# Two-way selective scans: the products with the chunk state split into 64x64 quarters of the array

### What is the reference?

```python
dA = jnp.transpose(dtc, (0, 1, 3, 2)) * A[None, None, :, None]
Acum = jnp.cumsum(dA, axis=-1)
diff = Acum[..., :, None] - Acum[..., None, :]
Lmat = jnp.where(tri, jnp.exp(diff), 0.0)
xdt = xc * dtc[..., None]
Y_diag = jnp.einsum('bcqhn,bcshn,bchqs,bcshp->bcqhp', Cc, Bc, Lmat, xdt)
decay_last = jnp.exp(Acum[..., -1:] - Acum)
states = jnp.einsum('bcqhn,bchq,bcqhp->bchpn', Bc, decay_last, xdt)
chunk_decay = jnp.exp(Acum[..., -1])
def step(S, inp):
    cd, st = inp
    return (cd[..., None, None] * S + st, S)
_, prev = jax.lax.scan(step, S0, ...)
Y_off = jnp.einsum('bcqhn,bchpn,bchq->bcqhp', Cc, prev, jnp.exp(Acum))
y = Y_diag + Y_off
```

### What was edited?

The values B and C are stored without zeros beside them (128x128 a unit, one load by DMA fewer a batch) and turned in one transpose instead of two. `from_state` and `to_state` are each one product over the whole 128x128 array with 384 columns before; after it, each is four products on 64x64 quarters with 192 columns (half of each head's channels), over two banks of PSUM. The scores become two quarters. The state is kept as [128, 2, 192], with the channel halves of one direction in the two halves of the partitions, so its decay needs a sum for each direction by itself (12 sums with masks a unit, not 9). The results of `from_state` and `to_state` lie in the same two banks, so `fade` also waits for `to_state`, and `from_state` for the state of the unit before.

```diff
-        masks = S.sb("masks", [128, 3 * 128 + SIDE])
-        later, upto, same = (masks[:, at * 128:(at + 1) * 128] for at in range(3))
-        seen = masks[:, 3 * 128:]
+        masks = S.sb("masks", [128, 4 * 128 + SIDE])
+        later, upto, forward, backward = (masks[:, at * 128:(at + 1) * 128] for at in range(4))
+        seen = masks[:, 4 * 128:]
         later_r = S.sb("later_r", [128, 128], F32R)
-        later_b, upto_b, same_b = (S.sb(n, [128, 128], BF16) for n in ("later_b", "upto_b", "same_b"))
+        later_b, upto_b, forward_b, backward_b = (S.sb(n, [128, 128], BF16) for n in ("later_b", "upto_b", "forward_b", "backward_b"))
...
-        bz = [S.sb2(f"bz{P}", [128, 2, 2, 2, NS], NBUF) for P in range(PAIRS)]
-        state, kept = S.sb2("state", [128, DI]), S.sb2("kept", [128, DI])
+        bz = [S.sb2(f"bz{P}", [128, 2, 2, NS], NBUF) for P in range(PAIRS)]
+        HP2 = HP // 2
+        HALF_DI = HEADS * HP2
...
+        state, kept = S.sb2("state", [128, 2, HALF_DI]), S.sb2("kept", [128, 2, HALF_DI])
...
+        xdt, toff = (S.sb2(n, [128, DI]) for n in ("xdt", "toff"))
+        xdd = S.sb2("xdd", [128, 2, HALF_DI])
...
+        bct = S.sb2("bct", [128, 2, 128], AHEAD)
+        UPTO, ALL, LATER = 0, 1, 3
+        ecum = S.sb2("ecum", [128, 3, HEADS], AHEAD)
...
+        os_ps = S.ps("os", [128, 2, 512])
+        off_ps, st_ps = os_ps[:, :, 0:HALF_DI], os_ps[:, :, HALF_DI:2 * HALF_DI]
...
+        CUM, TO_END, STEP, G = 128, 128 + LATER * HEADS, 128 + 4 * HEADS, 192
...
-        bct, ctc = S.sb2("bct", [128, 2, 128], AHEAD), S.sb2("ctc", [128, SIDE], AHEAD)
-        UPTO, ALL, LATER = range(3)
-        ecum = S.sb2("ecum", [128, 2, HEADS], AHEAD)
...
-        off_ps, st_ps = S.ps("off", [128, 512]), S.ps("st", [128, 512])
...
-        CUM, TO_END, STEP, G = 256, 256 + LATER * HEADS, 256 + 3 * HEADS, 320
...
-        N_LOADS = 7 * 16
+        N_LOADS = 6 * 16
...
-                for t in range(2):
-                    sp.dma_start(bz[P][s][there, :, t, 0], two_chunks(bc_dram, P, c)[:, :, values(P, t)]).then_inc(sem, 16)
+                sp.dma_start(bz[P][s][there].rearrange("p j t n -> p j (t n)"), two_chunks(bc_dram, P, c)[:, :, values(P)]).then_inc(sem, 16)
                 for j in range(2):
-                    both = chunk(bc_dram, P, c + j, 1)[:, (P + 2) * 2 * NS:(P + 3) * 2 * NS]
-                    sp.dma_start(bz[P][s][back, j, :, 1], both.rearrange("p (t n) -> p t n", t=2)).then_inc(sem, 16)
+                    sp.dma_start(bz[P][s][back, j].rearrange("p t n -> p (t n)"), chunk(bc_dram, P, c + j, 1)[:, values(P + 2)]).then_inc(sem, 16)
...
-                pool.tensor_tensor(heads(kept[P][:]), heads(state[P][:]), per_head(ecum[n % AHEAD][:, ALL], HP), ALU.mult).then_inc(kept_ready[P], 1)
+                both = lambda t: t[:].rearrange("p d (h c) -> p (d h) c", h=HEADS)
+                whole = ecum[n % AHEAD][:, ALL:ALL + 2].rearrange("p d h -> p (d h)").unsqueeze(2).to_broadcast([128, 2 * HEADS, HP2])
+                pool.tensor_tensor(both(kept[P]), both(state[P]), whole, ALU.mult).then_inc(kept_ready[P], 1)
...
-                    pe.transpose(misc_ps[P][:, t * 128:(t + 1) * 128], buffer(bz, n)[:, t].rearrange("p b n -> p (b n)"), ident[:])
-
-                for at, mask in ((UPTO, upto_b), (ALL, same_b), (LATER, later_b)):
+                pe.transpose(misc_ps[P][:, 0:128], buffer(bz, n).rearrange("p t n -> p (t n)"), ident[:])
+
+                for at, mask in ((UPTO, upto_b), (ALL, forward_b), (ALL + 1, backward_b), (LATER, later_b)):
...
-                pe.matmul(misc_ps[P][:, G:G + SIDE], bct[n % AHEAD][:, 0], ctc[n % AHEAD][:], start=True, stop=True).then_inc(g_ready[P], 1)
+                for d in range(2):
+                    ins = pe.matmul(misc_ps[P][part(d), G:G + SIDE], bct[n % AHEAD][part(d), d, part(d)], bct[n % AHEAD][part(d), 1 - d, d * HALF:d * HALF + SIDE], start=True, stop=True)
+                ins.then_inc(g_ready[P], 1)
...
             def from_state(n):
                 P, c = unit(n)
                 done(pe, s_ready, n - PAIRS)
                 done(pe, toff_ready, n - 1)
-                pe.matmul(off_ps[:, 0:DI], bct[n % AHEAD][:, 1], state[P][:], start=True, stop=True).then_inc(off_ready[P], 1)
+                done(pe, s_ready, n - 1)
+                for half, d in QUARTERS:
+                    ins = pe.matmul(off_ps[part(d), half], bct[n % AHEAD][part(half), 1 - half, part(d)], state[P][part(half), d], start=True, stop=True)
+                ins.then_inc(off_ready[P], 1)
 
             def to_state(n):
                 P, c = unit(n)
                 done(pe, xdd_ready, n)
-                done(pe, s_ready, n - 1)
-                pe.matmul(st_ps[:, 0:DI], buffer(bz, n)[:, 0].rearrange("p b n -> p (b n)"), xdd[P][:], start=True, stop=True).then_inc(st_ready[P], 1)
+                for d, half in QUARTERS:
+                    ins = pe.matmul(st_ps[part(half), d], buffer(bz, n)[part(d), 0], xdd[P][part(d), half], start=True, stop=True)
+                ins.then_inc(st_ready[P], 1)
...
+            QUARTERS = ((0, 0), (1, 1), (0, 1), (1, 0))
...
-                act.copy(bct[n % AHEAD][:].rearrange("p s n -> p (s n)"), misc_ps[P][:, 0:256])
-                act.copy(ctc[n % AHEAD][0:HALF], misc_ps[P][0:HALF, 128:128 + SIDE])
-                act.copy(ctc[n % AHEAD][HALF:128], misc_ps[P][HALF:128, 128 + HALF:128 + HALF + SIDE]).then_inc(bct_ready[P], 1)
+                act.copy(bct[n % AHEAD][:, 0], misc_ps[P][:, 0:128])
+                act.copy(bct[n % AHEAD][part(0), 1], misc_ps[P][part(1), 0:128])
+                act.copy(bct[n % AHEAD][part(1), 1, part(1)], misc_ps[P][part(0), part(1)]).then_inc(bct_ready[P], 1)
...
-                act.activation(ecum[n % AHEAD][:].rearrange("p s h -> p (s h)"), misc_ps[P][:, CUM:CUM + 2 * HEADS], ACT.Exp).then_inc(ecum_ready[P], 1)
+                act.activation(ecum[n % AHEAD][:].rearrange("p s h -> p (s h)"), misc_ps[P][:, CUM:CUM + 3 * HEADS], ACT.Exp).then_inc(ecum_ready[P], 1)
...
-                dve.tensor_tensor(heads(xdd[P][:]), heads(xdt[P][:]), per_head(misc_ps[P][:, TO_END:TO_END + HEADS], HP), ALU.mult).then_inc(xdd_ready[P], 1)
+                to_the_end = misc_ps[P][:, TO_END:TO_END + HEADS].unsqueeze(1).unsqueeze(3).to_broadcast([128, 2, HEADS, HP2])
+                dve.tensor_tensor(xdd[P][:].rearrange("p t (h c) -> p t h c", h=HEADS), halves(xdt[P]), to_the_end, ALU.mult).then_inc(xdd_ready[P], 1)
...
+                done(dve, st_ready, n)
                 done(dve, ecum_ready, n)
-                dve.tensor_tensor(heads(toff[P][:]), heads(off_ps[:, 0:DI]), per_head(ecum[n % AHEAD][:, UPTO], HP), ALU.mult).then_inc(toff_ready[P], 1)
+                so_far = ecum[n % AHEAD][:, UPTO].unsqueeze(1).unsqueeze(3).to_broadcast([128, 2, HEADS, HP2])
+                dve.tensor_tensor(halves(toff[P]), off_ps.rearrange("p t (h c) -> p t h c", h=HEADS), so_far, ALU.mult).then_inc(toff_ready[P], 1)
 
             def next_state(n):
                 P, c = unit(n)
                 done(dve, kept_ready, n)
                 done(dve, st_ready, n)
-                dve.tensor_tensor(state[P][:], st_ps[:, 0:DI], kept[P][:], ALU.add).then_inc(s_ready[P], 1)
+                dve.tensor_tensor(state[P][:], st_ps, kept[P][:], ALU.add).then_inc(s_ready[P], 1)
```

More of the change, by code:

```diff
@@ L1247, in scans @@
         UNITS = SIDE * PAIRS
-        masks = S.sb("masks", [128, 3 * 128 + SIDE])
-        later, upto, same = (masks[:, at * 128:(at + 1) * 128] for at in range(3))
-        seen = masks[:, 3 * 128:]
+        masks = S.sb("masks", [128, 4 * 128 + SIDE])
+        later, upto, forward, backward = (masks[:, at * 128:(at + 1) * 128] for at in range(4))
+        seen = masks[:, 4 * 128:]
         later_r = S.sb("later_r", [128, 128], F32R)
-        later_b, upto_b, same_b = (S.sb(n, [128, 128], BF16) for n in ("later_b", "upto_b", "same_b"))
+        later_b, upto_b, forward_b, backward_b = (S.sb(n, [128, 128], BF16) for n in ("later_b", "upto_b", "forward_b", "backward_b"))
         u = [S.sb2(f"u{P}", [128, 2, UW], NBUF) for P in range(PAIRS)]
-        bz = [S.sb2(f"bz{P}", [128, 2, 2, 2, NS], NBUF) for P in range(PAIRS)]
-        state, kept = S.sb2("state", [128, DI]), S.sb2("kept", [128, DI])
+        bz = [S.sb2(f"bz{P}", [128, 2, 2, NS], NBUF) for P in range(PAIRS)]
+        HP2 = HP // 2
+        HALF_DI = HEADS * HP2
+        state, kept = S.sb2("state", [128, 2, HALF_DI]), S.sb2("kept", [128, 2, HALF_DI])
         w_high, w_low = (S.sb2(n, [128, HEADS, SIDE], dtype=F32R) for n in ("w_high", "w_low"))
-        xdt, xdd, toff = (S.sb2(n, [128, DI]) for n in ("xdt", "xdd", "toff"))
+        xdt, toff = (S.sb2(n, [128, DI]) for n in ("xdt", "toff"))
+        xdd = S.sb2("xdd", [128, 2, HALF_DI])
         e, m_ = (S.sb2(n, [128, HEADS, SIDE]) for n in ("e", "m"))
         AHEAD = 4
-        bct, ctc = S.sb2("bct", [128, 2, 128], AHEAD), S.sb2("ctc", [128, SIDE], AHEAD)
-        UPTO, ALL, LATER = range(3)
```

(17 more changed lines are left out.)

### What did one profiled run look like?

One profiled execution on the slowest core, in us unless ns is written; L12 is line 12 of the kernel. 1 busy time (PEld: TensorE's weight loads), 2 busy tenths in 40 slices (PEclk: granted clock), 3 DMA queues, 4 the chain that ended last, 5 costly groups with the idle time before them and its releaser, 6 DMA issues. The chain is left out here.

```text
span 1215.7 us, 29068 instructions; the slowest of 8 cores (1202.5 to 1215.7 us)
## 1 busy us (share of the span) xinstructions
PE 1025.8 (84%) x11254; PEld 837.5 (69%) x11254; DVE 737.2 (61%) x1344; ACT 507.2 (42%) x1251; POOL 616.0 (51%) x530
## 2 busy tenths in 40 slices
PE   2499995777869978998539999999999999993687
PEld 1377775777868846877527777777777777772455
DVE  2522210021136628889938888888888888884895
ACT  2244442433433237787713333333333333331554
POOL 2300000000013047644259787988888888882794
PEclk9999997888878978998859999999999999997799
DMA  8366787888521011545674445777544344425993
GB/s 185 92 185 188 182 203 164 189 186 184 127 52 34 1 46 46 155 134 167 179 195 104 114 122 151 194 202 183 143 106 110 106 116 120 115 57 133 241 263 103
DMA packets 153258, 169.46 MB, mean 139 GB/s; under 512 B 78337, under 2 KB 136865, under 8 KB 151186
## 3 DMA queue, kind: packets, MB, share of 16 engines
q1 hardware_dynamic: 152978, 167.37, 54.3%
q10 hardware_dynamic: 144, 0.23, 0.1%
HBM read 106.82 MB, written 67.95 MB: 144 GB/s over the span
## 5 line engine op out<-in xcount | busy, mean ns | idle before, releaser
L1511 ACT ACTIVATE sc_e<-sc_ps_diff 128x672 f32<-128x672 f32 x112 | 81.9, 731 | 289.0 <-PE sc_ps_diff L1433 289.0
L1464 PEld LDWEIGHTS sc_ps_yd<-sc_xdt,sc_m 64*56 64x56 f32 x5376 | 148.1, 128 | 61.6 <-issue 61.6
L1385 POOL TENSOR_TENSOR sc_w_high<-sc_u,sc_masks 128x672 fp32r<-128x672 f32 x112 | 147.0, 1312 | 58.6 <-PE sc_ps_diff L1433 55.6
L1464 PE MATMUL sc_ps_yd<-sc_xdt,sc_m 64*56 64x32 f32 x5376 | 160.6, 214 | 0.0
L1385 POOL TENSOR_TENSOR sc_w_low<-sc_u,sc_masks 128x672 fp32r<-128x672 f32 x112 | 146.9, 1312 | 0.0
L108 POOL TENSOR_TENSOR mo_gl<-space,mo_gh 96x1344 fp32r<-96x1344 f32 x1 | 4.4, 4391 | 247.1 <-ACT mo_gh L690 247.1
L648 DVE TENSOR_TENSOR space<-tp_ps_tp,space 96x448 f32<-96x448 f32 x42 | 23.5, 613 | 154.0 <-PE tp_ps_tp L615 153.3
L1586 DVE TENSOR_TENSOR sc_y<-sc_ps_yd,sc_toff 128x384 f32<-128x384 f32 x112 | 62.5, 558 | 71.5 <-PE sc_ps_yd L1464 71.4
L638 ACT COPY tp_o<-tp_ps_op 56x896 f32<-56x896 f32 x36 | 59.4, 1651 | 105.5 <-PE tp_ps_op L605 105.5
L1447 PE MATMUL sc_ps_off<-sc_state,sc_bct 128*128 128x384 f32 x224 | 100.6, 531 | 0.0
L1564 DVE TENSOR_TENSOR sc_m<-sc_e,sc_ps_misc 128x672 f32<-128x672 f32 x112 | 95.7, 855 | 2.0 <-ACT sc_e L1511 1.6
(11 more groups left out here) (222 smaller groups left out, 2640.5 us busy)
## 6 DMA issues: line engine op xcount, KB each, us to landing
so_y<-y SPq DMA_DIRECT2D x56, 336.0 KB, 13.1
sc_u<-u SPq DMA_DIRECT2D x56, 224.0 KB
sc_u<-u SPq DMA_DIRECT2D x112, 112.0 KB
y<-sc_y SPq DMA_DIRECT2D x56, 168.0 KB
y<-sc_y SPq DMA_DIRECT2D x112, 84.0 KB
u<-space SPq DMA_DIRECT2D x16, 448.0 KB, 5.7
toeplitz<-tables SPq DMA_DIRECT2D x56, 126.0 KB
gated_w<-pr_xo SPq DMA_DIRECT2D x56, 126.0 KB
```

Source lines behind the costliest of these rows:

```text
L1385: ins = pool.tensor_tensor(part[P][:], per_head(record(n, r), SIDE), seen.unsqueeze(1).to_broadcast([128, HEADS, SIDE]), ALU.mult)
L1464: ins = pe.matmul(yd_ps[half * HALF:half * HALF + SIDE, cols], m_[P][rows, h], xdt[P][rows, cols], start=True, stop=True)
L1511: act.activation(e[P][:].rearrange("p (t h) q -> p t (h q)", t=2), diff_ps[:, :, 0:HH * SIDE], ACT.Exp).then_inc(e_ready[P], 1)
```

### How fast was the old version?

| | |
|---|---|
| time, median of 3 | 1219.51 us (1216.54 to 1220.82) |
| profiled execution | 1217.51 us, span of its slowest core 1215.7 us |
| spans of the 8 cores | 1202.5 to 1215.7 us |
| busy: PE, PEld | 1025.8 us (84%), 837.5 us (69%) |
| busy: DVE, ACT, POOL | 737.2 (61%), 507.2 (42%), 616.0 us (51%) |
| scan stage on the profiled core | products of `from_state` from 633.5 to 1101.8 us |

### What was predicted before the run?

TensorE was taken to bound the scans at 4.22 us a unit, with GpSimd next from unit 27 on. Taking 0.43 us off 112 units, 48 us, and nothing outside the scans, it predicted 1172 us, between 1150 and 1212 us.

### Did it help?

Change in run time: -4.4%.

The kernel after the change takes 1166.95 us (median of 4, 1163.2 us the lowest), against 1218.98 us for the kernel before in the same series. The ratio is 0.9564, 95% interval 0.9517 to 0.9612: 4.4% faster. One of the four executions (1193.13 us) fell into a slower state of the chip, in which the cores of one die show a lower granted clock, and is left out of the ratio, as is one of 1201.7 us from experiment 2.

What follows compares the result with a forecast made beforehand.

Steps and rivals of the forecast that it cites:

- TensorE is the limit before, GpSimd's work is not: In the scans, TensorE busy 100.00 of 100 us, 4.22 us a unit; GpSimd busy 3.67 us a unit.
- A state product falls from 0.73 to about 0.45 us with its loads, 0.55 to 0.6 us on both: `from_state` and `to_state`: four quarters side by side take about 0.36 us a step, 0.45 with loads.
- One transpose less saves 0.11 us, the three sums cost 0.08 us: TensorE's smaller steps in a unit: one transpose fewer saves 0.11 us, three more sums with masks cost 0.08 us.
- The scores gain 0.05 to 0.1 us: Score products of a unit on TensorE: may get 0.05 to 0.1 us shorter.
- TensorE's unit falls to about 3.55 us: TensorE's time for one unit of the scans falls from 4.22 to about 3.55 us.
- GpSimd is the next limit, 3.75 to 3.85 us a unit from unit 27 on and 3.65 us before; in sum 48 us saved: In the scans, GpSimd's unshrunk work limits from unit 27 on; 0.43 us off each of 112 units, 48 us.
- The new waits cost little: In the scans, `fade` starts late enough for `to_state`, and the previous state is done well before `from_state`.
- The way to the other side, quarters in turn, 1375 us: State products: quarters run one after another, about 1.4 us more a unit, kernel about 1375 us; no chance of its own.
- Between the two, two quarters at a time, the steps keep 0.73 us and the kernel ends near 1210 us: State products: only two quarters overlap, steps stay at 0.73 us, kernel near 1210 us; no chance of its own.

Runs made afterwards that it cites:

- experiment 2: Kernel after the change with the four products of `from_state` sent to the two diagonal quarters, two to each; 1164.26 us (one execution).

### Why the kernel became 4.4% faster, and not more

**The main cause.** TensorE set the pace of the scans, 4.22 us a unit without a gap, and the two products with the state were 1.46 us of it. On quarters of the array that run side by side they take 0.70 us. The proof that it is the overlap: with all four products of one step sent to the same quarter an instruction took 0.33 us, with four quarters 0.086 us, both at the granted clock of 0.50. With all four in use at the full clock the steps take 0.37 and 0.33 us, and 0.38 and 0.32 us with the quarters in another order (those that share rows next to each other). The other 0.11 us come from the smaller steps: `within` 0.15 and the transposes 0.11 us shorter, the sums with masks 0.15 us longer. With that, an undisturbed unit (no wait, full clock) takes 3.36 us, and nothing outside the scans changed (core 0: scans 52.1 us shorter, span 52.3 us).

The Trainium skill, "TensorEngine Tiling (Array Packing)", section "Key Properties", says that tiles of the array work independently and can load and multiply in parallel; the trace agrees, 0.37 us for eight instructions of which two in one quarter take 0.16 us each. The Trainium skill, "TensorE: Matmul & The Clock Gate", Part 3, section "Measured speedup vs the span model", gives 3.07 times for four tiles that share out the rows; here it is 3.8 times for four quarters.

**Point by point.**

- *TensorE is the limit before, GpSimd's work is not.* Right. Leaving out GpSimd's side work in the kernel before gave 1216.9 us, ratio 0.9983 (0.9962 to 1.0004).
- *A state product falls from 0.73 to about 0.45 us with its loads, 0.55 to 0.6 us on both.* Right in kind, too small: 0.76 us. Two turns of 0.16 us make 0.32 us, and the steps take 0.37 and 0.33 us, so the 0.09 us set aside for loads are mostly not paid.
- *One transpose less saves 0.11 us, the three sums cost 0.08 us.* The first is right. The sums took 0.15 us more: 0.025 us for each of 12 instructions is 0.31 us, and 0.07 us stand ahead of `from_state`, where the array now goes from whole to quartered. So the three sums cost what was forecast, and the step ahead of `from_state` was left out of the forecast. That step stood ahead of `within` before, whose weight loads started together with its products (both at 856.26 us) and now start ahead of them (854.31 against 854.47 us). `within` fell by 0.15 us, which was not in the forecast. That this is the change of layout is argued from these starts, not tested. The Trainium skill, "TensorEngine Tiling (Array Packing)", section "Key Properties", says that a change of tiling mode makes TensorE drain; the 0.07 us fit that.
- *The scores gain 0.05 to 0.1 us.* Missed: 0.02 us.
- *TensorE's unit falls to about 3.55 us.* This term was mis-sized: it is 3.36 us, 0.19 us less, 21 us over the scans.
- *GpSimd is the next limit, 3.75 to 3.85 us a unit from unit 27 on and 3.65 us before; in sum 48 us saved.* The limit is right and its size nearly: one unit of 4.27 and two of 3.36 us, 3.66 us on average, once it holds, and 13 us less in all when its side work is left out (ratio to before 0.9454 in place of 0.9564). But GpSimd was ahead by then and held TensorE up in turn only from about unit 66 on. What stood in its place in units 27 to 56 was not foreseen at all: 12 to 26 us a core of short stalls of TensorE and of units at half the clock after them. A unit forecast too long by 0.19 us and stalls left out of the forecast made up for each other, and so 52 us measured stand against 48 us forecast (51 us by the forecast's own unit times). That the sum came out is in part luck.
- *The new waits cost little.* Right: TensorE waited 0.7 us once for the state, in the last unit.
- *The way to the other side, quarters in turn, 1375 us.* Did not happen; and had it, the clock would have made it worse: with the four products of one of the two steps in one quarter the kernel took 1612.11 us.
- *Between the two, two quarters at a time, the steps keep 0.73 us and the kernel ends near 1210 us.* Did not happen either: all four overlap. The price of such a step was right: with `from_state` kept to two quarters the two steps together took 1.02 us in place of 0.70 us, so that step alone kept about 0.7 us.

**Where the rest of the gain went.** Undisturbed units would give 95 us, and 47 to 63 us arrive on the eight cores, 55 us on average. Some 13 to 17 us are GpSimd's side groups in the late units, and some 5 us more than before go in the first 27 units. Another 20 us a core, on average, go in units 27 to 56, where the next stage's data are loaded: 6.8 us of stalls in which TensorE has no instructions, 2.1 us of waits for GpSimd, and some 10 us (an estimate from 23 us at the lower clock) because after each stall of 2 us or more the granted clock is 0.50 and a unit takes 5.86 us in place of 3.36 us. The stalls come from late instructions: in the kernel after the change and in four variants of it, all 194 of them, on eight cores each, end 1.1 to 1.7 us after a block of TensorE's instructions has landed, and in the 3 us before such a block the DMA engines were busy 0.92 of the time, against 0.54 before the other blocks (kernel after the change).

Issuing the next stage's loads every third batch moved these stretches and gave 1165.75 us, nothing. The clearest sign that the rest of the gain is taken back is the kernel with two quarters in place of four for one step: its unit is 3.68 us in place of 3.36 us, its eight cores had 21.0 us of such stalls in place of 55.5 us and 1.7 us each at the lower clock in units 27 to 56 in place of 23 us, and it took 1164.26 us (one execution), as long as the faster array. What pays in this change is the way from 4.22 us to about 3.7 us; below that GpSimd, the stalls and the clock take nearly all of it back. That the slower unit has fewer stalls because it uses its instructions up more slowly fits the kernel before (a block of them every 7.4 us in place of 5.2 us, no stall), but is not tested by itself.

### What carries over to other kernels?

Products that fill a half of the rows and of the columns can be cut into 64x64 quarters with half the columns of output each, and run four at a time. Here each result of another row half has a PSUM bank of its own; no run tries one bank for both. Judge the gain by the next engine's busy time a unit (3.67 us of GpSimd here), not by TensorE's. A stage whose bound engine is busy 100% hides the others' hiccups; once it is faster, stalls cost more than their length through the clock: 8.9 us of waits a core became 20.0 us in units 27 to 56. Count the engine's instructions as well as its time, because they come by the same DMA engines as the data. Test whether the last part of a gain arrives by giving a part of it back on purpose.

### What did the runs show of the hardware?

- A busy TensorE is not enough for the high clock. With one quarter of the array used for the eight longest instructions of a unit, TensorE was busy 100.00 of 100 us and the granted clock was 0.50 through the whole of the scans, 858.9 us on each core. With the two diagonal quarters used for the same instructions it was 1.00 for 99% of the time of units 27 to 111. The Trainium skill, "TensorE: Matmul & The Clock Gate", Part 1, section "What's actually happening", says that activity releases the throttle; here 100.00 of 100 us busy in the profile did not release it.
- Small products cost about 25 ns each: three sums with masks (12 bf16 columns over the whole array) take 0.077 us, 25.6 ns each, and 48 instructions of `within` (32 f32 columns in a quarter) take 1.21 us, 25.2 ns each, where 28.3 ns stood before. The Trainium skill, "TensorE: Matmul & The Clock Gate", section "Wait — 56ns, not 53.3ns?", gives the same floor of about 25 ns from start to start; the trace agrees.
- TensorE's instructions come in blocks by DMA, and with the DMA engines full they can come late. The kernel before, with 16.5 products of TensorE a us (1646 in 100 us), had no stall from that; the kernel after has 25.7 (514 in 20 us) and 40 stalls on eight cores, of up to 2.9 us, each over 1.1 to 1.7 us after a block has landed. The kernel with two quarters for one step, at about 23 (462 in 20 us), had 23 stalls, of up to 2.3 us.
